# Turning the attention probabilities in 32x32 blocks instead of on TensorE

### What does this kernel compute?

```python
a = einsum('bhnd,bhmd->bhnm', q, k) * D**-0.5 + (adj + adj)[:, None]
a = where(any(a != 0, -1, keepdims=True), a, -inf)
p = where(isnan(softmax(a, -1)), 0.0, softmax(a, -1))
o = einsum('bhnm,bhmd->bhnd', p, v)          # 16 heads of 32
x = layernorm(x + o.reshape(B, N, D) @ Wo.T)
# then: expert = argmax of a router, out = adj @ (x @ W[expert]),
# batch norm by expert, relu, residual, layernorm
```

### What does the change do?

For all graphs but the last two, VectorE transposes the exponentials in 32x32 blocks (`flip`), four groups of 32 key nodes each, and the inverse row sums alike (`inv_flip`). GpSimd multiplies the two. Sixteen transfers a graph of 32 partitions x 2 KB then move the blocks between partitions into `probT`, read as `by_block`. TensorE's turning and ScalarE's copies remain for the last two graphs only. The transfers are issued by SyncE, whose program is now unrolled over all slots.

```diff
 
+        QUADS = 4
+        BLK = P // QUADS
+        flip = sb("flip", [P, QUADS, HEADS, BLK])
+        inv_flip = sb("inv_flip", [P, HEADS, BLK])
+        by_block = probT[:, :, :].rearrange("p h n -> p (h n)").rearrange("p (i h n) -> p i h n", i=QUADS, h=HEADS)
+
         RING = 10
...
                         "e p c d -> p (e c) d")).then_inc(ld_lo, 16)
+                b = t - 1
+                if live(b):
+                    for j in range(QUADS):
+                        wait(sp, block_normalised, QUADS * b + j + 1)
+                        for q in range(QUADS):
+                            sp.dma_start(by_block[BLK * j:BLK * j + BLK, q, :, :],
+                                         flip[BLK * q:BLK * q + BLK, j, :, :]).then_inc(exchanged[j], 16)
                 if isinstance(t, int) and t == B - 4:
...
 
-            run_slots(sp, slot, -4)
+            run_slots_unrolled(slot, -4)
             tail()
...
 
+                b = t - 1
+                if live(b):
+                    wait(pool, inv_flipped, b + 1)
+                    for j in range(QUADS):
+                        wait(pool, flipped, QUADS * b + j + 1)
+                        pool.tensor_tensor(flip[:, j, :, :], flip[:, j, :, :], inv_flip[:, :, :],
+                                           ALU.mult).then_inc(block_normalised, 1)
+
                 if u >= 2:
...
                     wait(pe, biased, HPC * t)
-                    wait(pe, probT_copied, C * (t - 1))
                     for c in range(C):
...
 
-                def turn(c):
-                    b = t - 1
-                    if not live(b):
-                        return
-                    if c == 0:
-                        wait(pe, normalised, b + 1)
-                        if live(t):
-                            wait(pe, biased, HPC * (t + 1))
-                        wait(pe, probT_copied, C * b)
-                    for h in range(HPC):
-                        last = pe.transpose(ps_heads[c][:, h * P:(h + 1) * P],
-                                            prob[:, pv_mod(u, -1, 2), HPC * c + h, :], ident[:, :])
-                    last.then_inc(turned, 1)
-
                 def times_v(c):
...
                         wait(pe, y_split, b - 1)
-                    wait(pe, probT_copied, C * b + c + 1)
+                        for j in range(QUADS):
+                            wait(pe, exchanged[j], 16 * QUADS * (b + 1))
                     for h in range(HPC):
                         col = (HPC * c + h) * HD
                         last = mm(ps_c[HD * h:HD * h + HD, c * P:(c + 1) * P],
-                                  v[:, pv_mod(u, -1, 4), col:col + HD], probT[:, HPC * c + h, :], True, True)
+                                  v[:, pv_mod(u, -1, 4), col:col + HD], by_block[:, :, HPC * c + h, :], True, True)
                     if c == C - 1:
...
                         [(w_hi["v"][:, j, :], w_lo["v"][:, j, :]) for j in range(C)]).then_inc(v_done, 1)
-                turn(0)
-                turn(1)
-                turn(2)
-                turn(3)
-
                 def adj_times_x1():
...
 
-                def copy_turned(c):
-                    if live(t - 1):
-                        wait(act, turned, C * (t - 1) + c + 1)
-                        wait(act, pv_done, t - 1)
-                        act.activation(probT[:, HPC * c:HPC * (c + 1), :].rearrange("p h n -> p (h n)"),
-                                       ps_heads[c][:, :], ACT.Copy).then_inc(probT_copied, 1)
-
                 def exps(b, par2, h0, h1):
...
                     act.activation(v[:, pv_mod(u, 2, 4), :], ps_a[:, :], ACT.Copy).then_inc(v_copied, 1)
-                for c in range(C):
-                    copy_turned(c)
-
                 b = t - 3
...
                     wait(dve, ld_adj[u % 2], 16 * (half(i, u) + 1))
-                    wait(dve, turned, C * (t - 1))
+                    wait(dve, flipped, QUADS * (t - 1))
                     for h in range(HPC):
...
                     wait(dve, exp_done, b + 1)
+                    wait(dve, inv_flipped, b)
                     dve.reciprocal(inv_sum[:, :], row_sum[:, p2, :]).then_inc(sum_inverted, 1)
+
+                    def flip_block(j):
+                        wait(dve, exchanged[j], 16 * QUADS * b)
+                        dve.transpose(flip[:, j, :, :], prob[:, p2, :, BLK * j:BLK * j + BLK]).then_inc(flipped, 1)
+
+                    flip_block(0)
                     wait(dve, sum_inverted, b + 1)
                     dve.scalar_tensor_tensor(out=inv_sum[:, :], in0=abs_max[:, p2, :], scalar=0.0,
                                              in1=inv_sum[:, :], op0=ALU.not_equal,
                                              op1=ALU.mult).then_inc(zero_rows_out, 1)
+                    flip_block(1)
                     wait(dve, zero_rows_out, b + 1)
-                    dve.tensor_tensor(prob[:, p2, :, :], prob[:, p2, :, :],
-                                      inv_sum[:, :].unsqueeze(2).to_broadcast([P, HEADS, P]),
-                                      ALU.mult).then_inc(normalised, 1)
+                    wait(dve, block_normalised, QUADS * b)
+                    dve.transpose(inv_flip[:, :, :], inv_sum[:, :].unsqueeze(2).to_broadcast([P, HEADS, BLK])
+                                  ).then_inc(inv_flipped, 1)
+                    flip_block(2)
+                    flip_block(3)
 
...
     arrays = {k: np.ascontiguousarray(a) for k, a in arrays.items()}
-    nc = bacc.Bacc("TRN2", target_bir_lowering=False, num_devices=1)
+    nc = bacc.Bacc("TRN2", target_bir_lowering=False, num_devices=1, dynamic_dma_scratch_size=1024)
     ins = [nc.dram_tensor(k, a.shape, F32, kind="ExternalInput").ap() for k, a in arrays.items()]
```

More of the change, by code:

```diff
@@ L199, in graph_block_program @@
         normalised = sem("normalised")
+        flipped = sem("flipped")
+        inv_flipped = sem("inv_flipped")
+        block_normalised = sem("block_normalised")
+        exchanged = [sem(f"exchanged{j}") for j in range(QUADS)]
         last_inverted = sem("last_inverted")
@@ L416, in tail @@
                 load_x(L)
-                sp.wait_ge(turned, C * B)
+                sp.wait_ge(turned, 2 * C)
                 load_place(3)
@@ L714, in scores @@
                 pe.wait_ge(biased, HPC * b)
-                pe.wait_ge(probT_copied, C * (b - 1))
                 for c in range(C):
@@ L724, in turn @@
                 if b < L:
-                    pe.wait_ge(normalised, b + 1)
+                    pe.wait_ge(normalised, 1)
                     pe.wait_ge(biased, HPC * (b + 2))
@@ L728, in turn @@
                     pe.wait_ge(last_normalised, c + 1)
-                pe.wait_ge(probT_copied, C * b)
+                    pe.wait_ge(probT_copied, C)
                 for h in range(HPC):
@@ L738, in times_v @@
                 for c in range(C):
-                    pe.wait_ge(probT_copied, C * b + c + 1)
+                    pe.wait_ge(probT_copied, C * (b - L + 1) + c + 1)
                     for h in range(HPC):
@@ L791, in sum_rows @@
                 at = (e * 2 + kind) * D
-                pe.wait_ge(probT_copied, C * B)
+                pe.wait_ge(probT_copied, 2 * C)
                 pe.wait_ge(moments_added, B - 2)
@@ L944, in copy_turned @@
                 for c in range(C):
-                    act.wait_ge(turned, C * b + c + 1)
+                    act.wait_ge(turned, C * (b - L + 1) + c + 1)
                     act.activation(probT[:, HPC * c:HPC * (c + 1), :].rearrange("p h n -> p (h n)"),
@@ L1139, in add_bias @@
                 dve.wait_ge(ld_adj[b % 2], 16 * (b // 2 + 1))
-                dve.wait_ge(turned, C * (b - 1))
+                dve.wait_ge(flipped, QUADS * (b - 1))
                 for h in range(HPC):
@@ L1148, in invert_sums @@
                 dve.wait_ge(exp_done, b + 1)
+                dve.wait_ge(inv_flipped, b)
                 dve.reciprocal(inv_sum[:, :], row_sum[:, b % 2, :]).then_inc(sum_inverted, 1)
@@ L1166, in normalise_last @@
                 dve.wait_ge(last_exp_done, c + 1)
-                dve.wait_ge(normalised, L)
+                dve.wait_ge(normalised, 1)
                 dve.reciprocal(inv_sum[:, heads], row_sum[:, L % 2, heads]).then_inc(last_inverted, 1)
```

### What did one profiled run look like?

The page is one execution under the profiler, slowest core; times in us unless marked ns, Lnnn a source line. Parts: engine busy times, 40 slices in busy tenths (PEclk is TensorE's granted clock), DMA queues, the critical chain, the costliest instruction groups (busy, mean ns, idle before and its releaser), DMA issues.

```text
span 2697.5 us, 61313 instructions
## 1 busy us (share of the span) xinstructions
PE 2570.3 (95%) x20258; PEld 2137.7 (79%) x20258; DVE 2101.4 (78%) x4083; ACT 1782.9 (66%) x6186; POOL 891.0 (33%) x527
## 2 busy tenths in 40 slices
PE   7899999999999999999999999999999999977665
PEld 6788888888888888888888888888888888865554
DVE  5977878777787787877877778777787787875887
ACT  4666666666666666666666666666666666665988
POOL 2133333223233233322323333323232233122877
PEclk9999999999999999999999999999999999988888
DMA  5545545445454454444545445445454454587997
GB/s 218 191 163 184 179 165 191 165 174 188 163 192 166 180 186 168 180 172 167 196 163 183 169 179 194 164 174 181 165 189 166 181 191 155 195 317 309 413 420 286
DMA packets 154767, 538.26 MB, mean 200 GB/s; under 512 B 17554, under 2 KB 50322, under 8 KB 107666
## 3 DMA queue, kind: packets, MB, share of 16 engines
q1 hardware_dynamic: 154514, 534.87, 53.3%
HBM read 425.75 MB, written 109.05 MB: 198 GB/s over the span
## 4 chain that ended last, share of the span: by engine, by line
PE 88%; DVE 3%; ACT 3%; ACTq 2%; issue 2%; POOL 0%; DMA 0%; SPq 0%; DVEq 0%; POOLq 0%
PE bank L541 79%; PE bank L592 8%; ACT bnT L1523 2%; ACTq L1507 2%; ACTq L1523 1%; PE bank L1419 1%; DVE prob L1049 1%; PE bank L1458 0%; DVE prob L1032 0%; DVE x_in L1588 0%; DVE table_area L1604 0%; ACT prob L873 0%; DMA prob<-wqT 0%; DVE abs_max L1060 0%; DVE neg_max L1055 0%
## 5 line engine op out<-in xcount | busy, mean ns | idle before, releaser
L873 ACT ACTIVATE prob<-prob,neg_max 128x128 f32<-128x128 f32 x2024 | 783.1, 395 | 7.8 <-DVE abs_max L1060 7.8
L497 POOL TENSOR_TENSOR norm<-norm,constants 128x1 f32<-128x1 f32 x125 | 68.5, 548 | 1402.0 <-DVE norm L1104 1402.0
L873 ACT ACTIVATION_READ_ACCUMULATOR prob<-prob,neg_max 128x1 f32 x2024 | 392.7, 194 | 0.0
L487 POOL TENSOR_TENSOR moments<-moments,conv 128x1024 f32 x122 | 296.2, 2428 | 233.7 <-ACT conv L920 208.1
L859 ACT ACTIVATE qk<-bank 128x512 f32<-128x512 f32 x256 | 152.6, 597 | 319.5 <-PE bank L541 319.5
L1032 DVE SCALAR_TENSOR_TENSOR prob<-bank,adj_in 128x512 f32<-128x512 f32 x508 | 314.4, 682 | 10.2 <-PE bank L541 10.2
L1049 DVE TENSOR_TENSOR prob<-prob,inv_sum 128x2048 f32<-128x2048 f32 x126 | 291.0, 2309 | 4.3
L1055 DVE TENSOR_REDUCE neg_max<-prob 128x16 f32<-128x2048 f32 x127 | 289.4, 2279 | 0.0
L1060 DVE TENSOR_REDUCE abs_max<-prob 128x16 f32<-128x2048 f32 x127 | 289.3, 2278 | 0.0
L473 POOL TENSOR_TENSOR xT_lo<-xT_in,xT_hi 128x1024 fp32r<-128x1024 f32 x62 | 274.8, 4432 | 5.0
L866 ACT ACTIVATE probT<-bank 128x512 f32<-128x512 f32 x504 | 260.3, 612 | 12.1 <-PE bank L592 12.1
(11 more groups left out here) (179 smaller groups left out, 5912.4 us busy)
## 6 DMA issues: line engine op xcount, KB each, us to landing
expert_hi<-expert_hi_scratch SPq DMA_DIRECT2D x123, 1024.0 KB, 4.8
expert_lo<-expert_lo_scratch SPq DMA_DIRECT2D x123, 1024.0 KB, 6.9
x_in<-x SPq DMA_DIRECT2D x128, 256.0 KB, 2.6
x_scratch<-x SPq DMA_DIRECT2D x128, 256.0 KB, 2.4
conv_in<-conv_scratch SPq DMA_DIRECT2D x32, 1024.0 KB, 11.9
x_in<-x_scratch SPq DMA_DIRECT2D x32, 1024.0 KB, 10.3
out<-x_in SPq DMA_DIRECT2D x32, 1024.0 KB, 13.6
xT_in<-xT SPq DMA_DIRECT2D x63, 512.0 KB, 3.5
```

The lines of the kernel that those rows point to most:

```text
L487: pool.tensor_tensor(acc, acc, conv[:, :, :].rearrange("p k d -> p (k d)"), ALU.add).then_inc(moments_added, 1)
L873: last = act.activation(prob[:, par2, h, :], prob[:, par2, h, :], ACT.Exp, bias=neg_max2[:, par2, h:h + 1], scale=2.0, accum_out=row_sum[: ...
```

### How fast was the old version?

| what | value |
|---|---|
| time, median of 3 runs | 2696.97 us (2695.55 to 2698.09) |
| the profiled execution, one of its own: its time by the profiler, which is its span | 2697.5 us |
| busy share PE, DVE, ACT, POOL | 95%, 78%, 66%, 33% |
| PE busy, 1000 to 1400 us | 400.00 of 400.00 us, granted clock 1.00 |
| DVE, ACT, POOL busy, 1000 to 1400 us | 312.90, 262.37, 120.81 us |
| DMA share, 1000 to 1400 us | 0.49, 177 GB/s |
| chain that ended last | PE 88% (matmuls L541 79%, turning L592 8%) |
| GpSimd split of x (L473) | x62, 4432 ns each |

### What did the forecast say?

TensorE bound the kernel before, at 18.6 us a slot; then a new loop of 17.1 us plus 0.4 us gives 17.5 us, 1.1 us less over 126 slots, about 140 us: 2,555 us, range 2,450 to 2,700 us.

### Did it help?

New time over old: 1.147, so slower.

The changed kernel takes 3093.94 us (median of 4 runs, 3086.41 to 3098.76) against 2697.53 us beside it: a ratio of 1.147, 95% interval 1.145 to 1.149, 396 us slower. A slot takes 21.8 us instead of the 18.6 us of the earlier trace rows.

The account below looks back on a forecast made before the run.

Parts of the forecast that it names:

- 1.9 us a slot on the turning: TensorE's turning, 82.0 us / 43 a slot (one graph), which the change takes off TensorE.
- a slot then falls to 16.7 us: Slot time without TensorE's turning, if nothing else bound; 18.6 us before.
- The new loop: Path from one graph's product with v to the next, through VectorE, GpSimd and SyncE; forecast at 17.1 us.
- the reciprocal wait for the last exponential: Scores start to reciprocal, which was said to wait for the last exp: 3.9 us.
- From the reciprocal to GpSimd's first block: Reciprocal, two block transposes, zero-row step and turned inverse on VectorE: an estimate of 2.3 us.
- the issue term: Sixteen issues on SyncE at 0.43 us spacing: 6.5 us to the last.
- First issue to product: Issues on SyncE, 6.5 us to the last, then a landing of 2.2 us: 8.7 us.
- the forecast 17.1 us: Sum of the loop's steps from one product with v to the next, a little above TensorE's own 16.7 us.
- The way to a slower kernel: Transfers land late behind expert loads, the late root adds: 19.2 us a slot, 2,770 us; chance of slower 0.21.
- 0.4 us a slot: Mean added because GpSimd splits x after the four blocks in two slots of four, delaying reciprocal root and VectorE.
- nearly even: VectorE's balance: one normalising pass of 2.29 us out, five block transposes of 0.57 us each, 2.9 us, in.

### Why was the prediction wrong?

The prediction had 2,555 us, faster by 140 us. The main cause of the 396 us lost is the time that SyncE needs to issue sixteen transfers one after another: 10.4 us a slot, in a loop in which the product with v has to wait for the last of them. With eight transfers instead of sixteen, half of the blocks left out, the kernel took 2717.6 instead of 3093.9 us.

- That TensorE was the bound before (busy 400 of 400 us) and spent 1.9 us a slot on the turning fits the traces. That a slot then falls to 16.7 us, if nothing else binds, no run shows: the shortest mean slot was 17.7 us. The new loop was right but for one link: product with v, scores, reciprocal, block transposes, GpSimd, SyncE, landing, next product. The prediction had the reciprocal wait for the last exponential; in the changed kernel it followed VectorE's bias on the scores in every slot from 800 to 1600 us, 0.9 us as a mean behind the last exponential. From the reciprocal to GpSimd's first block the loop measured 2.25 us for 2.3 us.
- The step that failed is the size of the issue term. The prediction took 0.43 us from one issue to the next, the spacing of two loads of expert weights in the kernel before. The sixteen transfers stand 0.63 us apart, 0.59 us each, as medians. First issue to product was put at 8.7 us and measured 12.0 us: 3.3 us of the 4.7 us by which the loop, 21.8 us, was longer than the forecast 17.1 us. It is not the bytes (with half of them an issue still took 590 ns and the kernel 3055.0 us), nor the unrolled program of SyncE (as a loop again: 10.3 us for the sixteen, 3066.1 us), nor chiefly GpSimd (with a quarter of its multiplication the sixteen took 10.2 us, the kernel 2950.4 us). What makes an issue of this kind dearer than the 0.33 us of a 256 KB load in the loop before is open: neither transfers between partitions in another shape nor these transfers with the `dynamic_dma_scratch_size` of before were tried.
- The way to a slower kernel that the prediction did name, transfers that land late behind the expert loads (2,770 us), was not what happened: they landed 2.0 us after their issue as a median, 3.5 us at most, from 800 to 1600 us.
- The loop also charged for its own pause. TensorE, which had run at a granted clock of 1.00 with no idle time, stood still until the exchange landed, and in the steady part its mean granted clock was 0.91. One product with v behind 2.85 us of idle time took 1.94 us at a granted clock of 0.50, the 1.2 GHz level; another behind 1.56 us took 1.08 us at 1.00, the 2.4 GHz level, as in the kernel before. The length of the pause alone does not decide it: behind 4.11 us a product took 1.08 us too. Scores took 1.9 us as a mean for 1.17 us before. The longer scores, with the bias behind them (0.8 us), and the longer product (0.5 us) make up 1.3 us of the other 1.4 us a slot; the prediction carried over the durations of a TensorE that never stops.
- The prediction added 0.4 us a slot because GpSimd would split x behind its four blocks and so take the reciprocal root late, and VectorE with it. That mechanism was wrong: GpSimd waited for VectorE before every root from 800 to 1600 us, 2.3 us at the least. VectorE was taken as nearly even, one pass of 2.29 us out and transposes of 2.9 us in. Its five transposes cost 0.67 us each and, more, small VectorE operations of 0.17 to 0.21 us were held until a GpSimd operation ended, by up to 2 us. With eight transfers, where TensorE waits for the exchange no more than 3 us in 800, a slot took 18.9 us, and these holds were a large part of it: in that kernel a GpSimd sum of the moments over 64 instead of 1024 elements took 0.9 us off the slot and 99 us off the kernel, and a GpSimd that multiplies a quarter of the heads 1.2 us and 139 us.
- The Trainium skill, Advanced Engine Details and Errata, section Miscellaneous Facts (GPSIMD Details), says that "Pool engine shares a read and a write interface with DVE (conflicts with DVE instructions in a 2-port perf mode or with two SBUF inputs)". The trace agrees: with eight transfers a router operation with two inputs in SBUF, which took 0.21 us as a mean before, took 2.02 us and ended with GpSimd's sum of the moments.

So even with half of the issues taken away, the 1.9 us freed on TensorE did not come out: that kernel stood at 1.009 times the time before, until GpSimd was made shorter as well.

### What carries over to other kernels?

When work leaves a full engine for a chain through three others, lay out the whole loop from one iteration to the next and price each link by what it does there: many small transfers by the issuing engine's time for that very kind, one after another, not by bytes or by the spacing of other loads. Then look for the next limit below it, above all VectorE and GpSimd at work at once, where a tiny operation can last until the large one beside it ends (2.02 us here, for 0.21 us). The Trainium skill, DMA: Bandwidth & Descriptors, section Rules for kernel authors, says that spreading transfers over several issuing engines "only saves sequencer issue time"; issue time is what bound here, but no run here spread the transfers.

### What did the runs show of the hardware?

- An issue on SyncE took 590 ns as a median for a transfer of 32 partitions by 2 KB or by 1 KB within the on-chip memory, and 0.33 us for a 256 KB load in the loop before; the two transfers landed 2.0 and 1.9 us after their issue.
- VectorE and GpSimd held each other in both directions. GpSimd's split of x took 4.54 us as a mean before, where it started with VectorE's normalising pass of 2.29 us, and 2.41 us after the pass was gone; small VectorE operations then waited instead, also one that reads a single tensor (the doubled maximum, 0.61 us for 0.17 us).
- A block transpose of 128x512 in 32-bit took VectorE 0.67 us, where the 128x2048 product of before took 2.29 us, 0.57 us for as many elements by division.
